# Last attention of a fused eight-layer kernel over 128 keys instead of 256, with fp32 instead of split fp32r products

## The edit

The attention takes only keys 0 to 127 (`NEAR`): half as many columns in scores, exponentials and probabilities, half as many transposes, and one instead of two products with KC per head. Queries, keys, heads and Bw are no longer split: scores and the output product are single fp32 matmuls. Each fp32 tile takes the place of a high and a low one, and the VectorE instructions that made the low parts are gone. The two halves of a step's probabilities, before two passes of the loop apart, are now divided, transposed and copied together. Numbers outside 0 to 127 add 1024 to what is compared with the expert limit, so they lead to the other branch, which waits for all engines and runs the whole program again with the old 256-key functions (`keys_wide`, `l3p_wide`, `l3x_wide`) and then `every`.

```diff
+NEAR, BAD = 128, 1024.0
 # class Segments, called at tile 3 of the feed-forward layer before
+        V.tensor_scalar(m.bad[:, 0, :], m.segf[:], 4.0 - (NEAR - 1), BAD, ALU.is_lt, ALU.mult).then_inc(seg.sem, 1)
+        V.tensor_scalar(m.bad[:, 1, :], m.segf[:], 4.0, BAD, ALU.is_gt, ALU.mult).then_inc(seg.sem, 1)
...
 # keys
+            for c in range(2):
+                i = mm3(T, B[1][:], m.kvch[:, c, :], m.kvcl[:, c, :], m.CTh[:, :, c, near], m.CTl[:, :, c, near],
+                        c == 0, c == 1)
...
+            T.matmul(B[1][:], m.krf[:, k - 5, :], m.KL[low, :], start=True, stop=True).then_inc(rope.sem, 1)
...
+            G.tensor_tensor(m.KR[:], m.tk[0][:], m.tk[1][:], ALU.add).then_inc(added.sem, 1)
...
 # l3p: scalar_join; vector_join is gone
-        A.copy(m.Bwh[:, 2 * q:2 * q + 2, :], B[join_bank(q)][:].rearrange("p (m n) -> p m n", m=2)).then_inc(boh.sem, 1)
+        A.copy(m.Bw[:, 2 * q:2 * q + 2, :], B[join_bank(q)][:].rearrange("p (m n) -> p m n", m=2)).then_inc(
+            m.joined.sem, 1)
...
 # l3x: tensor_score
-        for q in range(2):
-            c = slice(q * 128, q * 128 + 128)
-            for j, heads in enumerate((rope, latent)):
-                for n in range(3):
-                    for s, (r, Kh, Kl) in enumerate(heads):
-                        i = T.matmul(B[2 + s][:, q * 256:q * 256 + 256], (Qh, Qh, Ql)[n][r, j, c], (Kh, Kl, Kh)[n][r, w],
-                                     start=(j == 0 and n == 0), stop=(j == 1 and n == 2))
+        for h in range(2):
+            c = slice(h * 128, h * 128 + 128)
+            for j, K in enumerate((m.KR, m.KL)):
+                for s in range(2):
+                    r = slice(64 * s, 64 * s + 64)
+                    i = T.matmul(B[2 + s][:, c], m.Q6[k % 2][r, j, c], K[r, w], start=(j == 0), stop=(j == 1))
...
 # l3x: tensor_turn, once in a step instead of twice
+        for i in range(4):
+            r = T.transpose(B[4 + k % 2][:, i * 128:i * 128 + 128], m.p6n[k % 5][:, i, :], m.ident[:])
...
 # l3x: tensor_out
+        for s in range(2):
+            i = T.matmul(B[6][64 * s:64 * s + 64, 0:256], m.KC[:, k // 8, :], m.pt6n[k % 3][:, s, :], start=True,
+                         stop=True, tile_position=(0, 64 * s))
...
 # l3x: tensor_y
+        for h in range(2):
+            i = T.matmul(B[7][:, h * 256:h * 256 + 256], m.op6[k % 2][:, h * 128:h * 128 + 128], m.Bw[:, p, :],
+                         start=(p == 0 and h == 0), stop=(p == 7 and h == 1), skip_group_check=True)
...
 # l3x: scalar
+        A.copy(m.Q6[q % 2][:, 1, :], B[1][:, 0:256]).then_inc(qlh.sem, 1)
...
+        for i in (2 * s, 2 * s + 1):
+            a = A.activation(m.p6n[q % 5][:, i, :], m.sc6n[q % 3][:, i, :], ACT.Exp, bias=m.mn6n[q % 5][:, i:i + 1],
+                             scale=-1.0, accum_out=m.su6n[q % 5][:, i:i + 1])
...
 # l3x: vector_query, no vector_query_low behind it
+        V.tensor_tensor(m.qs6[j][:], B[0][:, 256:512], m.sint[:], ALU.mult).then_inc(qs.sem, 1)
+        V.tensor_tensor(rope, B[0][:, 0:256], m.cosa[:], ALU.mult).then_inc(qf.sem, 1)
+        V.wait_ge(*qf.at(q + 1))
+        V.tensor_tensor(rope, rope, m.qs6[j][:], ALU.add).then_inc(qa.sem, 1)
...
 # l3x: vector_masked
+                v = V.tensor_tensor_reduce(
+                    out=m.sc6n[q % 3][:, 2 * s + h, :], in0=B[2 + s][:, h * 128:h * 128 + 128],
+                    in1=m.nm6[:, 2 * (q // 8) + h, 0:NEAR], scale=-SC6, scalar=3.0e38, op0=ALU.add, op1=ALU.min,
+                    accum_out=m.mn6n[q % 5][:, 2 * s + h:2 * s + h + 1])
...
 # l3x: gpsimd
+                for i in range(4):
+                    p = m.p6n[q % 5][:, i, :]
+                    a = G.tensor_scalar(p, p, m.ri6n[q % 5][:, i:i + 1], 1.0, ALU.mult, ALU.mult)
...
 # router: tensor_total, one matmul more, and program
+        T.matmul(bank[0:1, 64:64 + 2 * NT], m.ones[:, 0:1], m.bad.rearrange("p a t -> p (a t)"), start=True,
+                 stop=True).then_inc(self.total.sem, 1)
...
     with nc.Else():
+        for part in again(nc, m, sig).values():
+            part()
+        m.slots_used = False
+        stages(nc, io, m, sig, keys_wide, l3p_wide, l3x_wide)
         for part in every(nc, io, m, sig).values():
             part()
```

More of the change, by code:

```diff
@@ new lines, in keys, with scalar_weights, gpsimd_weights, sync @@
+def keys(nc, io, m, sig):
+    T, V, A, G, S, B = nc.tensor, nc.vector, nc.scalar, nc.gpsimd, nc.sync, m.B
+    m.qrld, m.uqld, m.uvld = [sig(n, c) for n, c in (("load7", 16), ("load8", 32), ("load9", 32))]
+    m.w6h, m.w6l = sig("w6_hi", 2), sig("w6_lo", 2)
+    m.qrh, m.qrl = sig("w6_hi", 2), sig("w6_lo", 2)
+    lat, kv = sig("latents", 1), sig("latents_hi", 1)
+    rope, turned, added = sig("rope_keys", 2), sig("rope_turned", 2), sig("rope_added", 1)
+    rows, m.rows_done = sig("value_rows", 1), sig("value_rows_sbuf", 1)
+    square, m.window = sig("distance", 8), sig("window", 1)
+    seg = Segments(nc, m, sig)
+    m.keys_done, m.latents_read, m.dq_split = added.at(1), kv.at(1), m.w6l.at(2)
+    low = slice(0, 64)
+    near = slice(0, NEAR)
+    def scalar_weights():
+        A.wait_ge(*m.w6ld.at(48))
+        A.copy(m.kvch[:], m.kvcf[:]).then_inc(m.w6h.sem, 1)
+    def gpsimd_weights():
+        G.wait_ge(*m.w6h.at(1))
+        G.tensor_tensor(m.kvcl[:], m.kvcf[:], m.kvch[:].bitcast(F32), ALU.subtract).then_inc(m.w6l.sem, 1)
+    m.scalar_weights, m.gpsimd_weights = scalar_weights, gpsimd_weights
+    def sync():
+        S.dma_start(m.uq[:], io["w6_uq"]).then_inc(m.uqld.sem, 16)
+        S.dma_start(m.uk[:], io["w6_uk"]).then_inc(m.uqld.sem, 16)
+        S.dma_start(m.uv[:], io["w6_uv"]).then_inc(m.uvld.sem, 16)
+        S.dma_start(m.wo[:], io["w6_o"]).then_inc(m.uvld.sem, 16)
+    def tensor(k):
+        if k == 3:
+            T.wait_ge(*m.w6l.at(1))
+            for c in range(2):
+                i = mm3(T, B[1][:], m.kvch[:, c, :], m.kvcl[:, c, :], m.CTh[:, :, c, near], m.CTl[:, :, c, near],
+                        c == 0, c == 1)
+            i.then_inc(lat.sem, 1)
+        if k in (5, 6):
+            if k == 5:
+                T.wait_ge(*kv.at(1))
+            else:
+                T.wait_ge(*turned.at(1))
+            T.matmul(B[1][:], m.krf[:, k - 5, :], m.KL[low, :], start=True, stop=True).then_inc(rope.sem, 1)
+        if k == 9:
+            T.wait_ge(*turned.at(2))
+            for t in range(4):
+                i = T.transpose(B[1][:, t * 64:t * 64 + 64], m.KL[low, t * NEAR:t * NEAR + NEAR], m.ident[low, low])
+            i.then_inc(rows.sem, 1)
+        if k == 10:
+            T.wait_ge(*m.ahead[1024].hd.at(2 * NT))
+            T.wait_ge(*m.uqld.at(32))
+            for q in range(2):
+                m.tensor_absorb(q)
+            T.wait_ge(*m.uvld.at(32))
+            for q in range(2):
+                m.tensor_join(q)
+    def scalar(k):
+        if k == 4:
+            A.wait_ge(*m.tabld.at(80))
+            A.wait_ge(*seg.turned)
+        if 4 <= k < 12:
+            A.activation(m.nm6[:, k - 4, near], m.iota[:, near], ACT.Square, bias=m.segf[:, k - 4:k - 3]).then_inc(
+                square.sem, 1)
+        if k == 5:
+            A.copy(m.dqh[:], m.dqf[:]).then_inc(m.w6h.sem, 1)
+            A.wait_ge(*m.qrld.at(16))
+            A.copy(m.QSh[:], m.qrf[:, 1, :]).then_inc(m.qrh.sem, 1)
+        if k == 4:
+            A.wait_ge(*lat.at(1))
+            A.copy(m.KL[:], B[1][:]).then_inc(kv.sem, 1)
+    def vector(k):
+        if k == 3:
+            seg.vector()
+        if k in (6, 7):
+            if k == 6:
+                V.wait_ge(*m.tabld.at(80))
+            V.wait_ge(*rope.at(k - 5))
+            V.tensor_tensor(m.tk[k - 6][:].rearrange("p (a n) -> p a n", a=4),
+                            B[1][:].rearrange("p (a n) -> p a n", a=4),
+                            (m.cosk, m.sint)[k - 6][:, near].unsqueeze(1).broadcast_to([P, 4, NEAR]),
+                            ALU.mult).then_inc(turned.sem, 1)
+        if k == 10:
+            V.wait_ge(*rows.at(1))
+            V.tensor_copy(m.KC[:, 0:4, :], B[1][:, 0:256].rearrange("p (m n) -> p m n", m=4)).then_inc(
+                m.rows_done.sem, 1)
+    def vector_window():
+        V.wait_ge(*square.at(8))
+        V.tensor_scalar(m.nm6[:, :, near], m.nm6[:, :, near], 20.0, FAR, ALU.is_gt, ALU.mult).then_inc(m.window.sem, 1)
+    m.vector_window = vector_window
+    def gpsimd(k):
+        if k == 6:
+            G.wait_ge(*m.w6h.at(2))
+            G.tensor_tensor(m.dql[:], m.dqf[:], m.dqh[:].bitcast(F32), ALU.subtract).then_inc(m.w6l.sem, 1)
+            G.wait_ge(*m.qrh.at(1))
+            G.tensor_tensor(m.QSl[:], m.qrf[:, 1, :], m.QSh[:].bitcast(F32), ALU.subtract).then_inc(m.qrl.sem, 1)
+        if k == 8:
+            G.wait_ge(*turned.at(2))
+            G.tensor_tensor(m.KR[:], m.tk[0][:], m.tk[1][:], ALU.add).then_inc(added.sem, 1)
+    return {"tensor": tensor, "scalar": scalar, "vector": vector, "gpsimd": gpsimd, "sync": sync}
@@ new lines, in tensor_absorb, with join_bank, tensor_join @@
```

(354 more changed lines are left out.)

75 lines of the change are left out of this document (57 added, 18 removed).

## The computation

```python
kv_c = kv @ W_kvc                     # 64 latents a key
q_c = q @ W_dq                        # 96 latents a query
q_nope = (q_c @ W_uq)...; q_rope = _rope((q_c @ W_qr)..., lq)
k_nope = (kv_c @ W_uk)...; v = (kv_c @ W_uv)...; k_rope = _rope(kv_c @ W_kr, lk)
scores = (q_nope . k_nope + q_rope . k_rope) * scale
good = (k_ids <= qs) & (k_ids >= qs - LOOKBACK)     # qs = segment number, LOOKBACK = 8
attn = softmax(where(good, scores, -1e30))
return (attn @ v) @ W_o
```

## Where the time went without the edit

| | |
|---|---|
| time, median of 3 | 743.83 us (741.22 to 744.64) |
| profiled execution, its own time | 744.96 us |
| span in the profile | 743.2 us |
| TensorE matmuls busy | 661.5 us (89%) |
| VectorE busy | 586.0 us (79%) |
| ScalarE busy | 482.8 us (65%) |
| GpSimd busy | 406.3 us (55%) |
| chain that ended last | TensorE 49%, VectorE 29%, ScalarE 8%, GpSimd 5%, DMA 3% |

### One profiled run, no edit

One profiled execution on the slowest core, in us unless ns is written; L12 is line 12 of the kernel. 1 busy time (PEld: TensorE's weight loads), 2 busy tenths in 40 slices (PEclk: granted clock), 3 DMA queues, 4 the chain that ended last, 5 costly groups with the idle time before them and its releaser, 6 DMA issues.

```text
span 743.2 us, 15374 instructions
## 1 busy us (share of the span) xinstructions
PE 661.5 (89%) x5432; PEld 550.5 (74%) x5436; DVE 586.0 (79%) x1657; ACT 482.8 (65%) x1234; POOL 406.3 (55%) x534
## 2 busy tenths in 40 slices
PE   4998969876889979989999989897987999999974
PEld 3897867653579945768887777776766999999952
DVE  6776369897865879798777997995788899998666
ACT  4654557955945378768886676666434699999810
POOL 3444675983620125424553467476773377767764
PEclk9999976996999999999999999999989999999998
DMA  8996002300010050039100011014346399999393
GB/s 330 325 296 224 2 26 85 114 1 1 2 46 1 1 213 1 1 100 363 67 2 1 10 57 65 17 66 154 123 146 229 122 313 312 320 328 312 119 381 136
DMA packets 47541, 100.55 MB, mean 135 GB/s; under 512 B 7365, under 2 KB 27926, under 8 KB 45956
## 3 DMA queue, kind: packets, MB, share of 16 engines
q1 hardware_dynamic: 40212, 82.33, 32.7%
q0 software_dynamic: 7248, 17.18, 6.4%
HBM read 60.04 MB, written 43.12 MB: 139 GB/s over the span
## 4 chain that ended last, share of the span: by engine, by line
PE 49%; DVE 29%; ACT 8%; POOL 5%; issue 5%; DMA 3%; SPq 0%; DVEq 0%; POOLq 0%; ACTq 0%
PE bank L320 10%; PE bank L322 9%; PE bank L321 9%; PE bank L1951 4%; DVE sc L2073 3%; PE bank L1975 3%; PE bank L2688 3%; DVE X L2503 2%; PE bank L1962 2%; ACT p L988 2%; POOL hl L793 1%; DVE st L346 1%; DVE pt L998 1%; DMA rw<-rows_out 1%; DVE Ql L2065 1%
## 5 line engine op out<-in xcount | busy, mean ns | idle before, releaser
L2899 POOL DMA_INDIRECT rows_out<-ye,di x87 | 95.8, 1101 | 41.7 <-ACT ye L2776 20.6
L2136 POOL TENSOR_SCALAR p<-p,ri 128x256 f32<-128x256 f32 x128 | 63.9, 511 | 80.9 <-DVE ri L2100 80.2
L2031 ACT ACTIVATE p<-sc,mn 128x256 f32<-128x256 f32 x128 | 64.2, 503 | 45.5 <-DVE mn L2073 45.2
L2366 POOL DMA_INDIRECT slots_in<-row,si x64 | 66.6, 1040 | 16.5 <-issue 15.3
L320 PE MATMUL bank<-x7h,w7h 128*96 128x192 f32 x232 | 63.6, 274 | 0.0
L321 PE MATMUL bank<-x7l,w7h 128*96 128x192 f32 x232 | 59.4, 256 | 0.0
L322 PE MATMUL bank<-x7h,w7l 128*96 128x192 f32 x232 | 59.2, 255 | 0.0
L360 POOL TENSOR_TENSOR rs<-ve,neghalf 128x2 f32<-128x2 f32 x32 | 23.2, 726 | 57.0 <-DVE ve L354 56.7
L320 PE MATMUL bank<-w7h,h7h 96*128 96x256 f32 x164 | 48.7, 297 | 4.8 <-DVE h7l L2479 4.8
L2193 DVE TENSOR_TENSOR w7l<-w7f,w7h 128x640 fp32r<-128x640 f32 x60 | 48.9, 815 | 2.3 <-ACT w7h L2188 1.9
L2073 DVE CUSTOM_DVE_ANT_0 sc<-bank,nm 128x256 f32<-128x256 f32 x128 | 47.7, 416 | 3.1 <-PE bank L1951 2.8
(11 more groups left out here) (450 smaller groups left out, 2716.0 us busy)
## 6 DMA issues: line engine op xcount, KB each, us to landing
w7f<-in_w SPq DMA_DIRECT2D x64, 320.0 KB, 4.3
xe<-slots_in SPq DMA_DIRECT2D x29, 432.0 KB, 5.5
slots_in<-zt SPq DMA_DIRECT2D x7, 1728.0 KB, 17.6
rows_out<-zt SPq DMA_DIRECT2D x8, 1024.0 KB, 10.4
rw<-rows_out SPq DMA_DIRECT2D x4, 2048.0 KB, 8.0
w0raw<-in_w SPq DMA_DIRECT2D x3, 768.0 KB, 10.6
wo<-in_w_o SPq DMA_DIRECT2D x1, 2048.0 KB
raw<-in_w SPq DMA_DIRECT2D x2, 704.0 KB
```

The costliest lines, as they stand in the source:

```text
L2031: a = A.activation(m.p6[k2 % 5][:, s, :], m.sc6[k2 % 3][:, s, :], ACT.Exp, bias=m.mn6[k2 % 5][:, s:s + 1], scale=-1.0, accum_out=m.su6[k2 ...
L2136: i = G.tensor_scalar(m.p6[j][:, s, :], m.p6[j][:, s, :], m.ri6[j][:, s:s + 1], 1.0, ALU.mult, ALU.mult)
L2366: G.indirect_dma_start(out=m.buf_in, out_offset=bass.IndirectOffsetOnAxis(ap=m.si7[:, t, j:j + 1], axis=0), in_=m.row7[:, t, :], in_offset ...
L2899: G.indirect_dma_start(out=m.buf_out, out_offset=bass.IndirectOffsetOnAxis(ap=m.di7[:, q:q + 1], axis=0), in_=m.ye7[q % NY][:], in_offset= ...
```

## Forecast, written ahead of the run

TensorE was taken to bind the last attention, VectorE close behind. 46 us from 31 steps plus 3 from key preparation and Bw gave 743.8 - 49 = 695 us, range 680 to 712; faster 0.96, same 0.02, slower 0.02.

## On the chip

Change in run time: -3.6%.

| | before | changed |
|---|---|---|
| time, median | 744.24 us (741.22 to 751.1, 10 runs) | 716.54 us (713.64 to 723.88, 10 runs) |
| ratio | | 0.9638 (95% interval 0.9592 to 0.9684) |
| span in the profile | 743.2 us | 714.7 us |
| TensorE matmuls busy | 661.5 us | 624.8 us |
| VectorE busy | 586.0 us | 516.8 us |

The account below looks back on a forecast made before the run.

Parts of the forecast that it names:

- The prices foreseen for the fp32 matmuls: TensorE per attention step: scores 1.1 us, 0.5 saved; product with KC 0.55; output product up to 0.55 each for two, 0.3 lost.
- Some prices of the kernel before: TensorE per attention step before the change: transposes 1.2 us, to become 0.6; product with KC 1.1, to become 0.55.
- the 0.15 us for fewer waits: Last attention: some waits between TensorE and VectorE shrink, saving 0.15 us more in a step.
- A gain of 1.5 us a step: Last attention: 1.35 us of TensorE work saved plus 0.15 of waits, over 31 steps.
- that VectorE would stay behind TensorE: Last attention: VectorE saves 1.95 us a step, so it stays behind TensorE, and some waits between the two shrink.
- the way to end slower: Attention clock halved where TensorE pauses: 3.9 us of work takes 7.8 a step against 6.1, 795 us; slower had chance 0.02.
- The shorter key preparation: Key preparation, mostly beside the feed-forward layer: gives 3 us together with the missing split of Bw.
- the missing split of Bw: Bw is no longer split: gives 3 us together with the shorter key preparation.
- The second branch: The doubled other branch isn't run; the checks of segment numbers are tiny and off the path.
- the forecast of 46 us for the 31 steps: Last attention: 31 steps times 1.5 us saved is 46 us.

## Review

### Why the forecast of 695 us was too low

The kernel took 716.5 us against 744.2 before. The direction was right, the gain little more than half of the 49 us foreseen.

**The main cause of the gain is less work on TensorE in each step.** Where no routing (the router's work for finished rows) runs beside the attention, a step fell from 5.51 to 4.28 us, all of it back-to-back TensorE work: scores 1.09 us, product with KC 0.58, output product 1.06, transposes 0.47, queries 1.08. With TensorE work added to the changed kernel (the product with KC made three times, 0.88 us more) those steps grew by 0.83 us, so they are bound by TensorE. How much the lighter work on VectorE gave in the steps with routing no run separates. The prices foreseen for the fp32 matmuls came out (scores 1.1, KC 0.55, output up to 1.1). Some prices of the kernel before did not: its transposes were put at 1.2 us a step and its product with KC at 1.1, both from busy times, in which overlapping matmuls are counted over each other; in the chain of waits they took 0.88 and 1.01. So the transposes gave 0.41 us instead of 0.6 and the product with KC 0.43 instead of 0.55. The output product cost 0.15 us more than before instead of 0.3, the scores gave 0.54 where 0.5 was foreseen, and the 0.15 us for fewer waits did not come. A gain of 1.5 us a step was foreseen; it was 1.23, and over the 12 steps without routing, the first of which fill the pipeline and were shorter than 5.5 us before as well, 10.7 us instead of 18.

**The step that failed: that VectorE would stay behind TensorE and waits would only shrink, so that steps with routing beside them also gain 1.5 us.** These 19 routed steps went from 6.34 to 5.92 us each, a gain of 8.0 us instead of 28. Busy times were added up for each engine, and indeed no engine was full afterwards (VectorE 60%, GpSimd 55% of that stretch). What was left out is where each operation stands in the in-order queues. A step is two passes of the loop. Before, the transposes of a half step's probabilities came two passes of the loop after its reciprocal. The changed kernel makes both halves at once, one pass after the reciprocal. With the router's operations in front of the reciprocal on VectorE and of the division on GpSimd, TensorE waited 15.7 us for divisions in this stretch, up to 3.1 us at a time.

**Shown by the order alone, with the same work.** With the transposes, and with them the product with KC, the output product and the start of the router's work, one step later, and exactly the same work, the kernel took 687.9 us, 28.7 less than the changed kernel. The 19 routed steps took 88.3 us instead of 112.5, TensorE was busy 87.25 of 89 us, and its waits for the division in that stretch were gone. With reciprocal and division one pass earlier instead, the kernel took 705.7 us; with the reciprocal alone earlier 714.9 us, no difference that can be told from the changed kernel. The longest holes are thus GpSimd's: the division stood behind the router's power (0.72 us) and a scatter (1.16 us). With the reciprocal alone earlier, 3.5 us still passed in front of such a hole between its end and the start of the division.

**The clock took a second share.** Behind a wait of 3.14 us the granted clock was 0.66 in the next 5 us, part of them at the lower of its two levels, 1.2 and 2.4 GHz. It fell behind two more waits of this stretch, of 1.76 us (0.50 from 373 to 376 us) and of 3.14 us (0.52 from 465 to 470 us); over the 113 us with routing it was 0.94. Against the full level throughout, that is an estimated 6.8 us (0.06 x 113). Both kernels in which the waits of these steps became short (none over 1.3 us with reciprocal and division earlier, none for the division with the transposes later) had 1.00 there; the one in which they stayed had 0.94 again. So the 24.2 us between 112.5 and 88.3 are 15.7 us of waits, about 6.8 us of clock, and 1.7 us that are not assigned; the share of the clock is counted from these rows, and no run shows it apart from the waits. The Trainium skill ("TensorE: Matmul & The Clock Gate", HAM oscillation) describes a clock that falls after idle time between groups of matmuls and stays low into the next group; this trace agrees, with 3.14 us of idleness in front of the stretch at 0.66. The forecast had named the clock as the way to end slower, with a loss of 100 us; the fall was real, but a few short stretches. That price was itself too low: it took 3.9 us of TensorE work a step and 6.1 us for a step before, and the traces show 4.28 and, over the 31 steps, 5.83, which at half the clock would make, by an estimate from these two, about 828 us instead of 795.

**The smaller terms.** The shorter key preparation gave 3.4 us, against 3 foreseen for it and the missing split of Bw together. Another 1.3 us lie ahead of it, in layers that the change leaves alone: six profiles put the end of the attention before it between 252.8 and 258.4 us, so that is scatter between executions. The part behind the last query was 5.1 us shorter, which the forecast, counting 31 steps from query to query, had left out: it is the end of the attention itself, from the last query to the last addition to X 25.0 us before and 19.5 after. The second branch cost nothing that shows in the stretches.

Taken together, the forecast of 46 us for the 31 steps was near what the lighter work gives once the waits are gone: with the transposes moved, the stretch from the first to the last query took 132.2 us instead of 180.7 before. That the sum agrees is in part luck, since it was split as 18 and 28 us and came as 16.2 and 32.2. Without that move 18.7 of these 48.5 us were left; the order in the queues held back the rest.

### What to carry to other kernels

When a change makes a pipelined step shorter, recount the lag between stages in time, not in passes: latencies that two long passes had hidden (exponentials, reciprocal, a division of 1.4 us, another task's operation in the same queue) need not fit in one short pass. Sums of busy time give a floor; then walk once around every ring of waits and add what stands in front of each link in its queue, in the stretch where other work shares the queues. If all engines show spare time and the fastest still waits, move the consumer later by one step, if the buffers are deep enough, as the five of the probabilities were here.

### What the hardware showed that was not expected

- Halving the columns of a GpSimd multiplication from 256 to 128 took its median only from 480 to 372 ns, and ScalarE's exponential went from 506 to 396 ns, without the reading of its sum, which stayed at 187 and 188 (128 instructions of each kind in both kernels): most of the cost of such an instruction stays when its columns are halved. VectorE's masking went from 415 to 283 ns on average in the steps with routing.
- A wait of TensorE can cost more than its length: with the transposes one step later, its waits for the division were 19.0 us less (from 20.9 to 1.9 in the whole kernel), and the kernel was 28.7 us faster. Part of the rest is the clock, by the estimate above; how the remainder splits is not shown.
- The clock fell behind a shorter wait too: in the changed kernel the granted clock was 0.50 behind a wait of 1.76 us, while in the routed steps of the kernel with reciprocal and division earlier, with 11 waits of at most 1.3 us, it was 1.00.
